# Head normalizers of a linear attention laid out over all 512 nodes of a group instead of 128

**Trace summary.** One profiled execution on the slowest core, in us unless ns is written; L12 is line 12 of the kernel. 1 busy time (PEld: TensorE's weight loads), 2 busy tenths in 40 slices (PEclk: granted clock), 3 DMA queues, 4 the chain that ended last, 5 costly groups with the idle time before them and its releaser, 6 DMA issues. The chain is left out here.

```text
span 4101.2 us, 77806 instructions
## 1 busy us (share of the span) xinstructions
PE 3731.3 (91%) x20988; PEld 3148.5 (77%) x20988; DVE 2490.6 (61%) x7461; ACT 2113.8 (52%) x5215; POOL 1193.8 (29%) x1530
## 2 busy tenths in 40 slices
PE   3799999999849999999999688988886999999997
PEld 1599999999739999999999566666664677777775
DVE  9644554455465555555555477777775567667665
ACT  0466666666424454444444456666663454454452
POOL 0333330000142222222222233333332454454452
PEclk9999999999869999999999899999998999999998
DMA  1133332323312222222222223222223433333321
GB/s 63 57 107 116 114 115 106 116 113 115 115 48 84 86 85 85 85 86 86 84 87 86 87 91 96 94 98 93 98 94 101 134 113 123 123 112 123 123 102 40
DMA packets 224350, 398.13 MB, mean 97 GB/s; under 512 B 32794, under 2 KB 114842, under 8 KB 224314
## 3 DMA queue, kind: packets, MB, share of 16 engines
q1 hardware_dynamic: 177306, 271.66, 19.6%
q10 hardware_dynamic: 25184, 84.56, 5.2%
q0 software_dynamic: 21824, 41.50, 3.4%
HBM read 253.23 MB, written 167.66 MB: 103 GB/s over the span
## 5 line engine op out<-in xcount | busy, mean ns | idle before, releaser
L1255 PE MATMUL ps_h<-w_next,features_t_parts 128*128 128x346 f32 (+2 forms) x7680 | 1518.2, 347 | 75.1 <-DVE features_t_parts L1136 75.1
L1255 PEld LDWEIGHTS ps_h<-w_next,features_t_parts 128*128 128x128 f32 x7680 | 1246.2, 189 | 201.3 <-issue 95.9
L1064 ACT ACTIVATE features_t<-ps_t,bias_c 128x128 f32<-128x128 f32 x1296 | 370.7, 369 | 338.8 <-PE ps_t L1249 332.1
L1008 POOL TENSOR_TENSOR features_t_parts<-features_t,features_t_parts 128x512 fp32r<-128x512 f32 x160 | 206.7, 1292 | 1014.8 <-ACT features_t_parts L1071 1014.8
L707 PE MATMUL ps_h<-w,x_norm_t 128*128 128x346 f32 x2844 | 466.5, 321 | 1.6 <-DVE x_norm_t L628 1.6
L707 PEld LDWEIGHTS ps_h<-w,x_norm_t 128*128 128x128 f32 x2844 | 458.1, 189 | 8.4 <-issue 1.9
L1050 ACT ACTIVATE weights_steep<-ps_b,exponent_shifts 128x64 f32<-128x64 f32 x656 | 215.1, 328 | 406.5 <-DVE exponents L1156 406.5
L1181 DVE SCALAR_TENSOR_TENSOR state<-state,base_scale,ps_a 128x256 f32<-128x256 f32 x648 | 267.6, 474 | 45.1 <-PE ps_a L1241 45.0
L1143 DVE TENSOR_REDUCE edge_max<-ps_b 128x4 f32<-128x256 f32 x164 | 69.1, 421 | 327.1 <-PE ps_b L1225 327.1
L1895 PE MATMUL ps_rot<-g_xn_t,wq 128*128 128x512 f32 x960 | 246.1, 407 | 13.2 <-DMA g_xn_t<-x_norm_t_parts 13.2
L1930 PE MATMUL ps_rot<-mix_out_w,g_q_parts 128*128 128x512 f32 x960 | 243.7, 403 | 2.9 <-DVE g_z L1757 2.1
(11 more groups left out here) (355 smaller groups left out, 6257.4 us busy)
## 6 DMA issues: line engine op xcount, KB each, us to landing
state<-h_table SPq DMA_DIRECT2D x166, 520.0 KB, 3.6
h_table<-next_rows SPq DMA_DIRECT2D x80, 520.0 KB, 2.7
h_table<-h_rows ACTq DMA_DIRECT2D x79, 520.0 KB, 2.7
g_xn_t<-x_norm_t_parts SPq DMA_DIRECT2D x80, 512.0 KB, 5.6
x_norm_t_parts<-x_norm_t ACTq DMA_DIRECT2D x79, 512.0 KB, 3.5
gnn_out<-next_rows SPq DMA_DIRECT2D x80, 256.0 KB, 2.0
x_rows<-in_x_dram SPq DMA_DIRECT2D x78, 256.0 KB, 2.6
g_x_sum<-in_x_dram SPq DMA_DIRECT2D x39, 512.0 KB, 3.8
```

What stands on the lines that cost most here:

```text
L1008: e.tensor_tensor(ft[:, p, 1, D:HC], ff[:, 1, :], ft[:, p, 0, D:HC].bitcast(f32), ALU.subtract).then_inc(S["second_ready"], 1)
L1064: last = e.activation(ff[:, j, b * P:(b + 1) * P], pst[:, b * P:(b + 1) * P], ACT.Relu, bias=bcol[:, 4 * j + b:4 * j + b + 1])
L1255: last = e.matmul(out, ft[:, p, a, k * P:(k + 1) * P], w[:, b, k, c0:c1], start=(k == 0 and n == 0), stop=(k == KH - 1 and n == 2))
```

**Timings so far.**

- time, median of 3 runs: 4102.81 us (4099.74 to 4106.72)
- the profiled execution's own time: 4102.81 us
- its span: 4101.2 us
- TensorE matmul busy (PE): 3731.3 us, 91%
- VectorE busy (DVE): 2490.6 us, 61%
- ScalarE busy (ACT): 2113.8 us, 52%
- GpSimd busy (POOL): 1193.8 us, 29%
- mean granted TensorE clock: 0.971 of full speed

**Computes.**

```python
xn = (x - mu) / jnp.sqrt(var + EPS_LN) * ln_gamma + ln_beta
qkv = (xn @ qkv_w.T + qkv_b)            # q, k, v by head
q = jax.nn.elu(q) + 1.0
k = jax.nn.elu(k) + 1.0
kv = jnp.einsum('bhnd,bhne->bhde', k, v)
k_sum = jnp.sum(k, axis=2)
out = jnp.einsum('bhnd,bhde->bhne', q, kv)
normalizer = jnp.einsum('bhnd,bhd->bhn', q, k_sum)
out = out / (normalizer[..., None] + EPS_NORM)
out = out @ out_w.T + out_b
return out + residual
```

**Patch.** Before, `measure` made 16 products a round: for each chunk k and each tile j one of 128 nodes, with a 32-column `ks` that holds the two heads of chunk k in its own columns, summed over k into rows 32*j and up of PSUM. So head h of tile j lay on row 32*j+h, in 128 columns. After, it makes four products, one for each chunk k, over all 512 nodes; each fills rows 32*k and up, and nothing is summed over k. The normalizers of chunk k lie on rows 32*k, 32*k+1 (the copies for the low part on the next two), in 512 columns. The epsilon add, the reciprocal and the rounding then cover 128x512 elements instead of 128x128, and the four products of 32x128 that split them become one of 128x512. The buffer of the inverted normalizers takes the place of `K["kv"]`, which is not read any more then. The reciprocal moves behind the sum of the second tile, and the split behind the layer norm's shift, ahead of the results. The masks in `tail_weights` follow the new layout, with two selects for `heads_stage` instead of eight.

```diff
--- before.py
+++ after.py
@@ -1337,7 +1337,7 @@
     bm = sb("head_mask", [P, P])
     sels = sb("rows_stage", [GROWS, 2 * P])
     heads = sb("heads_stage", [P, D])
-    lows = sb("low_rows_stage", [P, GT * 8])
+    lows = sb("low_rows_stage", [P, 8])
     kvm = sb("kv_masked", [P, KD, P])
     kvt = sb("kv_turned", [P, KD, P])
     pst = [st.enter_context(nc.psum_tensor(f"ps_owt{i}", [P, D], f32)) for i in range(2)]
@@ -1396,12 +1396,12 @@
                                    pattern=[[-1, NE], [0, 32]], channel_multiplier=1))
 
         by_head = heads[:, :].rearrange("p (k g c) -> p k g c", k=KD, g=2)
-        for j in range(GT):
-            for r in (0, 8):
-                c.link(e.affine_select(out=by_head, in_=by_head, compare_op=ALU.not_equal, fill=1.0, base=-32 * j - r,
-                                       pattern=[[-2, KD], [-1, 2], [0, 64]], channel_multiplier=1))
-        c.link(e.affine_select(out=lows[:, :].rearrange("p (j h) -> p j h", j=GT), in_=lows[:, :].rearrange("p (j h) -> p j h", j=GT),
-                               compare_op=ALU.not_equal, fill=-1.0, base=-8, pattern=[[-32, GT], [-1, 8]], channel_multiplier=1))
+        for r in (0, 2):
+            c.link(e.affine_select(out=by_head, in_=by_head, compare_op=ALU.not_equal, fill=1.0, base=-r,
+                                   pattern=[[-32, KD], [-1, 2], [0, 64]], channel_multiplier=1))
+        low_by_head = lows[:, :].rearrange("p (k g) -> p k g", k=KD)
+        c.link(e.affine_select(out=low_by_head, in_=low_by_head, compare_op=ALU.not_equal, fill=-1.0, base=-2,
+                               pattern=[[-32, KD], [-1, 2]], channel_multiplier=1))
         e.engine_nop().then_inc(mask, 1)
 
     @block.tensor
@@ -1430,7 +1430,7 @@
         e.wait_ge(mask, 1)
         c.link(e.memset(T["ks"][:, :, :], 0.0))
         for k in range(KD):
-            for r in (2 * k, 2 * k + 8):
+            for r in (0, 2):
                 c.mark(e.tensor_scalar(T["ks"][:, k, r:r + 2], bm[:, 0:P:64], K["kv"][:, k, P:P + 1], None, ALU.mult))
 
         c.mark(e.tensor_tensor(T["xs"][:, :], K["stat"][:, :, 0], K["stat"][:, :, 2], ALU.mult))
@@ -1476,10 +1476,8 @@
     xt, qp, zt = (sb(n, [P, 2, KD, GN], f32r) for n in ("g_xn_t", "g_q_parts", "g_zn_t"))
     qf = sb("g_q", [P, KD, GN])
     qe = sb("g_q_exp", [P, 2, GN])
-
-    rn = sb("g_norm", [P, P])
-
-    rh, rs = sb("g_norm_high", [P, P], f32r), sb("g_norm_parts", [P, GN], f32r)
+    rn = K["kv"][:, :, :].rearrange("p k d -> p (k d)")[:, 0:D]
+    rh, rs = sb("g_norm_high", [P, GN], f32r), sb("g_norm_parts", [P, GN], f32r)
     hg = sb("g_hidden", [P, 2, GN])
     hs = sb("g_hidden_parts", [P, 2, 2, GN], f32r)
     bn = sb("g_bn", [P, 6])
@@ -1719,7 +1717,6 @@
         e.sem_inc(S["c_taken"], 1)
         e.sem_inc(S["gs_ready"], 1)
         cb.mark(e.memset(g3[:, :, :], 0.0))
-        cb.mark(e.memset(rs[:, :].bitcast(f32), 0.0))
         cb.link(e.memset(run[:, :], 0.0))
         e.sem_inc(S["out_ready"], 3 * GT)
 
@@ -1739,16 +1736,19 @@
                 e.wait_ge(S["qp_lo"], r * KD + KD)
             e.scalar_tensor_tensor(qf[:, j, :], qe[:, j % 2, :], 1.0, bank("q", j)[:, :], ALU.min, ALU.add).then_inc(S["q_ready"], 1)
 
-        def norms(r):
+        def norms_taken(r):
             e.wait_ge(S["m_done"], r + 1)
-            e.tensor_scalar(rn[:, :], psc[:, 0:P], 1e-8, None, ALU.add).then_inc(S["m_taken"], 1)
+            e.tensor_scalar(rn[:, :], psc[:, :], 1e-8, None, ALU.add).then_inc(S["m_taken"], 1)
+
+        def norms_inverted(r):
             e.wait_ge(S["m_taken"], r + 1)
             cr.link(e.reciprocal(rn[:, :], rn[:, :]))
+
+        def norms_parts(r):
+
             cr.link(e.tensor_copy(rh[:, :], rn[:, :]))
-            for j in range(GT):
-                rows = slice(32 * j, 32 * j + 32)
-                e.scalar_tensor_tensor(rs[rows, j * P:(j + 1) * P], rh[rows, :].bitcast(f32), T["part"][rows, 0:1], rn[rows, :],
-                                       ALU.mult, ALU.add).then_inc(S["rs_ready"], 1)
+            e.scalar_tensor_tensor(rs[:, :], rh[:, :].bitcast(f32), T["part"][:, 0:1], rn[:, :], ALU.mult, ALU.add)\
+             .then_inc(S["rs_ready"], 1)
 
         def summed(u, p, j):
             e.wait_ge(S["o_done"], u * GT + j + 1)
@@ -1770,7 +1770,7 @@
             a, b, c = on
             u, g = r - 1, r - 2
             at = (lambda n: n) if isinstance(r, int) else e.snap
-            ca.base, cb.base, cr.base = at((r - 1) * STEPS_A), at((r - 2) * STEPS_B + 3), at(r * STEPS_R)
+            ca.base, cb.base, cr.base = at((r - 1) * STEPS_A), at((r - 2) * STEPS_B + 2), at(r * STEPS_R)
             ca.n = cb.n = cr.n = 0
             for js in ((0, 1), (2, 3)):
                 if b:
@@ -1790,7 +1790,7 @@
             if c:
                 gates(g)
             if a:
-                norms(r)
+                norms_taken(r)
             if c:
                 e.wait_ge(S["gt_done"], g + 1)
                 e.tensor_copy(gs[:, :], pss[0:GROWS, 0:GN]).then_inc(S["gs_ready"], 1)
@@ -1803,6 +1803,8 @@
                     e.tensor_tensor(hg[:, j, :], hg[:, j, :], bank("g", j)[:, :], ALU.mult).then_inc(S["hg_ready"], 1)
             if b:
                 summed(u, 1 - p, 1)
+            if a:
+                norms_inverted(r)
             if b:
                 for j in (2, 3):
                     summed(u, 1 - p, j)
@@ -1810,6 +1812,8 @@
                 e.wait_ge(S["sd_ready"], u + 1)
                 ca.link(e.reciprocal(r3[:, :], sd[:, :]))
                 e.scalar_tensor_tensor(n3[:, :], mv[:, :, 0], -1.0, r3[:, :], ALU.mult, ALU.mult).then_inc(S["zs_ready"], 1)
+            if a:
+                norms_parts(r)
             if c:
                 for j in range(GT):
                     result(g, p, j)
@@ -1910,15 +1914,13 @@
                 e.wait_ge(S["m_taken"], r)
             for k in range(KD):
                 e.wait_ge(S["q_ready"], r * KD + k + 1 + KD)
-                for j in range(GT):
-                    last = e.matmul(psc[32 * j:32 * j + 32, 0:P], T["ks"][:, k, :], qf[:, k, j * P:(j + 1) * P],
-                                    start=(k == 0), stop=(k == KD - 1))
+                last = e.matmul(psc[32 * k:32 * k + 32, :], T["ks"][:, k, :], qf[:, k, :], start=True, stop=True)
             last.then_inc(S["m_done"], 1)
 
         def spread_norm(r, j, on):
 
             wait_bank(e, r, on, "n", j)
-            e.wait_ge(S["rs_ready"], r * GT)
+            e.wait_ge(S["rs_ready"], r)
             e.matmul(bank("n", j)[:, :], T["head"][:, j * P:(j + 1) * P], rs[:, :], start=True, stop=True).then_inc(S["n_done"], 1)
 
         def mix(r, j, on):
```

**Effect.** New time over old: 1.011, so slower.

The changed kernel took 4148.46 us (median of 4 runs, 4142.32 to 4151.56) against 4101.88 us (4 runs) for the kernel before on the same chip: a ratio of 1.011, 95% interval 1.0093 to 1.0128. That is 46.6 us slower, with the forecast at 4125 us and its range ending at 4146 us.

The account below looks back on a forecast made before the run. TensorE was taken to bound the tail. Longer head sums and freed mix waits cancel; the last g_out 1.3 us later gives +25 us over 19 rounds, fewer selects return about 1 us: 4125 us, range 4102 to 4146.

Parts of the forecast that it names:

- the split: VectorE, behind the second sum: a product of about 0.74 us, part of 4.65 us gained there with gaps.
- the longer head sums: TensorE, last head-sum: one product of 512 columns instead of four of 128 side by side, about +0.65 us a round.
- TensorE bounds the tail: Tail's steady stretch: TensorE busy 730.5 of 742 us, VectorE 514; VectorE matters only where it makes TensorE wait.
- the wide reciprocal: VectorE, behind the second sum: a reciprocal over 512 columns, estimated at 3.35 us.
- the last g_out was to come 1.3 us later: End of VectorE's stretch in each round: TensorE's fourth norm product moves with it, +25 us over 19 rounds.
- The front of the chain: VectorE's round: about 3.1 us go out, 0.7 us come in; the stretch to the last g_out begins 0.9 us earlier.
- The idle times: VectorE's stretch to the last g_out: idle time of some 2.4 us, against 4.65 us of work gained.
- the mix waits: TensorE's mix matmuls: waits of 0.22, 0.25 and 0.21 us in the round shown are freed.
- these two cancel: TensorE's round: the longer head-sum, about +0.65 us, and the freed waits of the mix matmuls cancel.
- the gain of the six selects that fell away: Six affine selects fewer give back about 1 us, as the small weights land at nearly the old time.
- The strongest way to a faster kernel: Tail: TensorE's query matmuls absorb VectorE's delay, mix waits vanish at 0.5 us a round, 4093 us; faster had chance 0.17.

**Why the prediction was wrong in size.**

The change costs 46.6 us (4148.5 against 4101.9), mainly because the reciprocal over 512 columns instead of 128 delays VectorE's last g_out (the experts' results), on which TensorE's next round waits. With that reciprocal cut back to 128 columns, and everything else of the change kept, the kernel took 4102.2 us, against 4100.2 for the kernel before in the same comparison. The forecast of 4125 us had the direction and this mechanism, and missed in one step of the sum: it set the longer head sums (TensorE's products that give the normalizers) against the waits for a free bank that its mix products (the output projection) lose, and let the two cancel.

- Right: TensorE bounds the tail, and the change acts through VectorE's work between the second of its four sums (a mixed tile plus x) and the last g_out. The estimate of 3.35 us for the wide reciprocal, from 0.95 us at 128 columns and 0.18 at 4, was measured as 3.35. TensorE's waits for g_out went from none listed to 18.1 us in 735.
- Right in its total, not in its parts: the last g_out was to come 1.3 us later. Counted from the first mix product it came 1.43 us later (20.29 to 21.72). The front of the chain gained 1.4 us and not 0.9, and the split took 1.15 us and not 0.74. The idle times that were to take up a part of the work (0.21, 0.40, 0.27, 0.81 and 0.94 us) add up to 2.63 us, not to some 2.4. That these errors left the total so near is luck.
- Right as terms: the longer head sums were put at +0.65 us a round and measured +0.62; the mix waits were put at -0.68 and measured -0.67.
- Wrong, and the step that failed: that these two cancel. They lie at different places of the path. The head sums stand before the first mix product, and all that follows starts later: cutting them to 128 columns gave back 0.63 us a round (4135.1 us). The mix waits lie beside VectorE's chain from that product to the last g_out. Without them TensorE reaches the norm products earlier and waits there, 1.33 us for the norm product at 3554.24 us. With the new order and the old narrow layout, those waits were gone as well (12.20 us instead of 12.87 from the first mix product to the first product of the experts' outputs), and the round was 43.99 us against 43.97: no gain, as VectorE's split grew from 1.47 to 2.22 us beside GpSimd and held the last g_out back. Only with the short reciprocal did the two cancel (43.97 + 0.62 - 0.67 = 43.92 us, measured 43.91), because there TensorE is the path from end to end (733.5 us busy of 735).
- Put at about 1 us and not seen: the gain of the six selects that fell away. GpSimd's selects for `heads_stage` took 1.48 us instead of 6.34, but the first query product waits for a transfer, and came 1.81 us earlier, where the code ahead of the tail, which is the same, already ended 1.77 us earlier. In the four kernels with the fewer selects, 43.2 to 44.6 us lie between the last product ahead of the tail and that query product, and 44.6 in the two with the old number.
- Not foreseen: TensorE's clock. In the kernel before, the granted clock reads 1.00 over these rounds. In the changed kernel, 4 of the 9 rounds from 3416 to 3833 us read 0.96, and they take 46.8 us on average instead of 46.1. Rounds that read 1.00 waited as long for g_out (1.03 to 1.33 us) as those that read 0.96, so why it falls in some and not in others stays open. In the lines below, the clock (third number from the end) is 1.00 while the wait begins, then 0.83, and 0.50 in the third stretch, which is the lower level, 1.2 GHz of 2.4:

```profile
3552.00:3554.00 2.00, 0.92 (x4) 0.39 (x3) 1.97 (x4) 1.42 (x2) 1.92 (x2) 1.00 0.96 371
3554.00:3556.00 2.00, 1.65 (x4) 0.78 (x4) 2.00 (x4) 0.00 (x0) 0.03 (x1) 0.83 0.00 0
3556.00:3558.00 2.00, 2.00 (x10) 1.82 (x10) 0.97 (x2) 1.59 (x3) 1.44 (x2) 0.50 0.05 23
3558.00:3560.00 2.00, 2.00 (x9) 1.68 (x8) 1.68 (x3) 0.72 (x2) 1.89 (x2) 0.82 1.02 422
```

The sum by round is now 1.43 (last g_out) + 0.62 (head sums) + 0.29 left over = 2.34 us. The leftover agrees with the slower clock. Of the 16 rounds between the norm products at 3277 and 4018 us, ten read 1.00 and take 46.06 us on average, and 43.97 + 1.43 + 0.62 is 46.02. The other six read 0.96 and take 46.77, which makes 0.27 us over the 16. That part is read from the trace and was not tried by a run of its own.

These 16 rounds are 37.4 us longer than the same ones of the kernel before, and the round ahead of them 0.9 us. The rest is at the ends. The first norm product, with no second stage in its round yet to hide the reciprocal, came 1.4 us later although the tail began 1.8 us earlier. The next round added 1.7 us, and the stretch from the norm product at 4018 us (3977 before) to the end 2.3 us. Together that is 43.7 us, the difference of the two spans (4144.9 and 4101.2). Behind the start of the tail these two executions differ by 45.5 us; the medians of all runs lie 46.6 us apart.

The strongest way to a faster kernel that the forecast named, 4093 us, needed VectorE's delay to vanish behind TensorE's queries. It can't: the norm products stand first in the round, ahead of the queries.

With the narrow layout, placement was no help and no harm: the new order alone took 4104.3 us (ratio 1.0009). With the wide one it matters: the wide work put back to its old place took 4170.6 us, 22 us more than the changed kernel. Part of that is the clock, which read 0.96 there in every steady round: its 24 mix products behind the wait took 7.4 us instead of 5.8.

**What to carry to other kernels.**

Before two changes on different engines are set against each other, ask where each lies on the path that closes the loop. A wait that vanishes beside another engine's chain returns as a wait at the place where the two meet. A layout that packs fewer, wider products for TensorE is paid on VectorE by the columns of each partition; for an operation as slow per element as the reciprocal (3.35 us at 512 columns) that price can exceed all that is saved. Even an engine that is busy only 61% of the time sets the round where its work sits ahead of the release of a bank. And a wait can cost more than its length: where TensorE stood still for 1.98 us a round, the products behind it lost 1.84 us more at a lower clock.

**What the runs showed of the hardware.**

- The reciprocal costs 6.25 ns for each further element of a partition: 0.953 us at 128 columns and 3.353 at 512. A cast over the same two widths took 0.226 and 0.420 us.
- The split product of VectorE, with both large inputs in SBUF, took 0.75 us in the first round, where GpSimd had no g_zn to make, and in all 20 rounds of the kernel with the work in front. It took 1.15 us in every later round of the changed kernel, where it ran beside GpSimd's g_zn. The four narrow ones took 1.47 us alone and 2.22 beside it. The Trainium skill, "SBUF — State Buffer", section "Who interferes with whom", says that a VectorE instruction with two inputs in SBUF contends with a GpSimd instruction that reads SBUF, because its second input comes through a read interface that both share; these durations agree with that.
- Head sums in single column groups did overlap. From the load of the last chunk's product to the next stage's first load it is 0.97 us (3579.39 to 3580.36), for the two recorded passes of that product. At this pace all eight passes would take 3.9 us one after another, and they fit in 1.84 us. The Trainium skill, "TensorE: Matmul & The Clock Gate", section "Part 3: Packing small matmuls — row/col tiling", describes this: small products in different tiles of the array run at the same time; the 1.84 us agree. Four side by side for one chunk, as before, still finished sooner behind the last q (0.62 us a round) than one long one.
- The granted clock fell behind standstills of TensorE. With the wide work put in front of the gates' copy, TensorE waited 1.98 us a round, and every steady round read 0.96, with 24 mix products taking 7.40 us instead of 5.78. In the changed kernel, with waits of 1.03 to 1.33 us, six of 16 rounds read 0.96; with no such wait (short reciprocal, and the kernel before) every steady round read 1.00.
